# A language-model tower: second key group placed by selection matmuls, query parts stored and loaded in separate steps, half of w1 loaded early, scores 13 units behind the maxima

## The diff under test

The first score tiles are issued 13 units behind the units in place of 15. The keys of group 1 are placed into k6 as those of group 0 are: two selection matmuls and two ScalarE copies for each half of the keys; only groups 2 to 7 pass through DRAM. A query part is stored in one place of SyncE's order and loaded in a later one, in place of store, wait and load together. Four of w1's eight pieces are requested during the embedding, ahead of the loop, and the sums of their absolute values run before the first scores. The projections beside the steps, and the clipping of w1, have new steps. From step 116 the two score tiles of a step belong to that step alone, where before they were taken in pairs of steps.

```diff
-LEAD = UNITS + 7
+LEAD = UNITS + 5
...
-W1_LOAD_AT, W1_LOAD_STEPS = 1, 3
+W1_ORDER, W1_EARLY = (4, 5, 6, 7, 0, 1, 2, 3), 4
+W1_LOAD_AT, W1_LOAD_STEPS = 2, 3
 LATER_AT = 78
 SLACK_STEPS = (4, 7)
-ABS_AT = (4, 71)
+W1_ABS_STEPS = [-11, -8, -5, -2, 7, 12, 15, 20]
+W2_ABS_AT = 71
 MEAN_AT = 3
-CLIP_FIRST, ROUND_EARLY = 39, 3
+CLIP_SLACK, CLIP_FIRST, ROUND_EARLY = (1, 5), 37, 3
...
+ALONE_AT = (STEPS - LEAD + 1) // 2 * 2
+
+
 def tick_items(k):
 
-    return [(k // 2 * 2 + h, 1 - k % 2) for h in range(2)]
+
+    return [(k, x) for x in range(ROW_TILES)] if k >= ALONE_AT else [(k // 2 * 2 + h, 1 - k % 2) for h in range(2)]
 
 
 def item_of(k, x):
 
-    return 2 * (k // 2 * 2 + 1 - x) + k % 2
-
-
-def piece_steps(first):
-
-    return [k for k in range(first, STEPS) if k % TB in SLACK_STEPS][:W_CHUNKS]
+    return 2 * k + x if k >= ALONE_AT else 2 * (k // 2 * 2 + 1 - x) + k % 2
...
+SELECTIONS, NEXT_KEYS = 2 + TILE_HEADS, 1 + TILE_HEADS
+PLACED_GROUPS = 2
...
-BESIDE = [(-1, "values", 0), (0, "query", 4), (1, "query", 5), (3, "values", 1), (4, "values", 2), (6, "values", 3),
-          (7, "values", 4), (9, "values", 5), (10, "values", 6), (12, "values", 7), (14, "query", 6), (17, "query", 7),
-          (22, "query", 8), (27, "query", 9), (34, "query", 10), (39, "query", 11), (50, "query", 12),
-          (55, "query", 13), (66, "query", 14), (71, "query", 15), (82, "query", 16), (87, "query", 17)]
+BESIDE = [(-1, "values", 0), (0, "query", 4), (1, "query", 5), (2, "keys", 0), (3, "query", 6), (4, "keys", 1),
+          (5, "query", 7), (6, "values", 1), (7, "values", 2), (9, "values", 3), (10, "values", 4), (12, "values", 5),
+          (13, "values", 6), (14, "values", 7), (18, "query", 8), (23, "query", 9), (34, "query", 10), (39, "query", 11),
+          (50, "query", 12), (55, "query", 13), (66, "query", 14), (71, "query", 15), (82, "query", 16),
+          (87, "query", 17)]
...
-                                 k_parts[:, part, half * BANK:(half + 1) * BANK]).then_inc(S.k_st[half], 16)
+                                 k_parts[PLACED_GROUPS * HD:, part, half * BANK:(half + 1) * BANK]).then_inc(S.k_st[half], 16)
...
-                    sp.dma_start(k6[rows, 1:, half * BANK:(half + 1) * BANK],
-                                 A.k_dram[half, :, :, 1:].rearrange("i d g t -> (i d) g t"),
+                    sp.dma_start(k6[rows, PLACED_GROUPS:, half * BANK:(half + 1) * BANK],
+                                 A.k_dram[half].rearrange("i d g t -> (i d) g t"),
...
-            def move_queries(i):
-
-                m, half = query_half(i)
-                sp.wait_ge(S.qk_lo, i + 1)
-                for n in range(3):
-                    to, src = store_queries(m, half, n)
+            def store_part(n):
+
+                m, half = n % QM, n // QM
+                sp.wait_ge(S.qk_lo, (FIRST_PARTS + HT * n) if n else max(FIRST_QUERIES) + 1)
+                for i in range(3):
+                    to, src = store_queries(m, half, i)
                     sp.dma_start(to, src).then_inc(S.q_st[m][half], 16)
+
+            def load_part(n):
+
+                m, half = n % QM, n // QM
                 sp.wait_ge(S.q_st[m][half], 3 * 16)
+                placed = 0 if n else TILE_HEADS * HQ
                 for x in range(ROW_TILES):
                     to, src = load_queries(m, half, x)
-                    sp.dma_start(to, src).then_inc(S.q_load[m][half], 16)
+                    sp.dma_start(to[:, placed:], src[:, :, placed:]).then_inc(S.q_load[m][half], 16)
...
             store_keys(0)
-            sp.wait_ge(S.qk_lo, max(FIRST_QUERIES) + 1)
-            for n in range(3):
-                to, src = store_queries(0, 0, n)
-                sp.dma_start(to, src).then_inc(S.q_st[0][0], 16)
+            store_part(0)
+            store_keys(1)
+            load_part(0)
             load_keys(0)
-            sp.wait_ge(S.q_st[0][0], 3 * 16)
-            for x in range(ROW_TILES):
-                to, src = load_queries(0, 0, x)
-                sp.dma_start(to[:, TILE_HEADS * HQ:], src[:, :, TILE_HEADS * HQ:]).then_inc(S.q_load[0][0], 16)
-            store_keys(1)
             load_keys(1)
+            store_part(1)
             for s in range(len(SEGMENTS)):
-                for step, kind, i in BESIDE:
-                    if kind == "query" and i % HT == HT - 1 and s == (step + UNITS - 1) // UNITS:
-                        move_queries(i)
                 place_max(s)
+
+                if s == 0:
+                    load_part(1)
+                part = s // 2 + 2
+                if part < QM * QH:
+                    (store_part if s % 2 == 0 else load_part)(part)
...
+                    for piece in W1_ORDER[:W1_EARLY]:
+                        load_piece(0, piece)
...
-                n, rest = divmod(k - W1_LOAD_AT, W1_LOAD_STEPS)
-                if rest == 0 and 0 <= n < W_LOADS:
-                    if n == 0:
+                later_piece, rest = divmod(k - W1_LOAD_AT, W1_LOAD_STEPS)
+                if rest == 0 and 0 <= later_piece < W_LOADS - W1_EARLY:
+                    if later_piece == 0:
                         pool.wait_ge(S.v_ps, TB)
                     pool.wait_ge(S.s2, 2 * k)
-                    load_piece(0, n)
+                    load_piece(0, W1_ORDER[W1_EARLY + later_piece])
...
+            def place_next(half):
+
+                act.wait_ge(S.next_selected, half + 1)
+                for x in range(ROW_TILES):
+                    rows = slice(x * TILE_ROWS, x * TILE_ROWS + PART_ROWS)
+                    act.activation(k6[rows, 1, half * BANK:(half + 1) * BANK], beside_bank("keys", half)[rows, :],
+                                   ACT.Copy).then_inc(S.next_placed, 1)
...
+                    if w + c:
+                        act.wait_ge(S.abs, w * W_CHUNKS + c)
+                    act.activation(abs_junk, chunk[piece], ACT.Abs, accum_out=abs_part[:, w, c:c + 1]).then_inc(S.abs, 1)
...
+            def next_keys(half):
+
+                for part in range(2):
+                    last = pe.matmul(beside_bank("keys", half), select[:, NEXT_KEYS, part, :],
+                                     k_parts[:, part, half * BANK:(half + 1) * BANK], start=(part == 0), stop=(part == 1))
+                last.then_inc(S.next_selected, 1)
...
                 if g == 0:
                     pe.wait_ge(S.placed, 3 * ROW_TILES)
                 elif g == 1:
+                    pe.wait_ge(S.next_placed, 2 * ROW_TILES)
+                elif g == PLACED_GROUPS:
...
-                pe.wait_ge(S.exp, item_of(k, 0) + 1)
+                pe.wait_ge(S.exp, max(item_of(k, x) for x in range(ROW_TILES)) + 1)
```

More of the change, by code:

```diff
@@ L101, in unit_place, with piece_steps @@
     return x, c // TILE_HEADS, c % TILE_HEADS
+ALONE_AT = (STEPS - LEAD + 1) // 2 * 2
 def tick_items(k):
-    return [(k // 2 * 2 + h, 1 - k % 2) for h in range(2)]
+    return [(k, x) for x in range(ROW_TILES)] if k >= ALONE_AT else [(k // 2 * 2 + h, 1 - k % 2) for h in range(2)]
 def item_of(k, x):
-    return 2 * (k // 2 * 2 + 1 - x) + k % 2
-def piece_steps(first):
-    return [k for k in range(first, STEPS) if k % TB in SLACK_STEPS][:W_CHUNKS]
+    return 2 * k + x if k >= ALONE_AT else 2 * (k // 2 * 2 + 1 - x) + k % 2
+def piece_steps(first, slack):
+    return [k for k in range(first, STEPS) if k % TB in slack][:W_CHUNKS]
 def weights_at(k, steps):
     return [(w, at.index(k)) for w, at in enumerate(steps) if k in at]
-ABS_STEPS = [piece_steps(first) for first in ABS_AT]
-CLIP_STEPS = [piece_steps(CLIP_FIRST), [STEPS - LEAD + c for c in range(W_CHUNKS)]]
+ABS_STEPS = [W1_ABS_STEPS, piece_steps(W2_ABS_AT, SLACK_STEPS)]
+CLIP_STEPS = [piece_steps(CLIP_FIRST, CLIP_SLACK), [STEPS - LEAD + c for c in range(W_CHUNKS)]]
 ROUND_STEPS = [[k - ROUND_EARLY for k in CLIP_STEPS[0]], [ROUND_LAST + 2 * c for c in range(W_CHUNKS)]]
@@ L208, in attention_semaphores @@
     S.placed = sem("selected_rows_placed")
+    S.next_selected = sem("next_keys_selected")
+    S.next_placed = sem("next_keys_placed")
     S.k_load = [sem("first_keys_loaded"), sem("other_keys_loaded")]
@@ L326, in core_programs @@
         k_parts = parts_region[:, q_size:q_size + k_size].rearrange("p (s t) -> p s t", s=2)
-        select = sb("select", [P, 1 + TILE_HEADS, 2, P], F16)
+        select = sb("select", [P, SELECTIONS, 2, P], F16)
         q6, k6 = M.q6, M.k6
@@ L365, in beside_bank @@
         def beside_bank(kind, which):
-            return banks[:, S2_BANKS[use_at[kind, which] % len(S2_BANKS)], 0:P]
+            return banks[:, S2_BANKS[use_at[kind, which] % len(S2_BANKS)], 0:BANK if kind == "keys" else P]
         def part_of(i):
@@ L515, in _ @@
                                         ).then_inc(S.gather[t], 16)
[L516 to L529, removed]
             def load_piece(w, n):
@@ L543, in load_piece @@
                                src).then_inc(S.ffn_w[w][n], 16)
+            for t in range(TB):
+                pool.wait_ge(S.p_var, t + 1)
```

(54 more changed lines are left out.)

## The program it belongs to

```python
h = W_eff[x]                                    # 4 x 1024 tokens, width 512
xn = _layernorm(h)
q, k, v = xn @ Wq, xn @ Wk, xn @ Wv             # 32 query heads, 8 key/value heads, head size 16
attn = softmax(einsum('bhqd,bhkd->bhqk', q, k) * 16 ** -0.5)
h = h + einsum('bhqk,bhkd->bhqd', attn, v) @ Wo
u = gelu(silu(bitlinear158(_layernorm(h), w1, b1)))     # 512 -> 2048, int8 activations, ternary weights
h = h + bitlinear158(layer_norm(u, ln_g, ln_b), w2, b2) # weight scale: 1 / mean(abs(w))
```

## Where the time went without the edit

| | before |
|---|---|
| time, median of 3 runs | 368.36 us (367.89 to 370.76) |
| profiled execution, time | 368.3 us |
| its span, slowest core | 366.3 us (cores 360.0 to 366.3) |
| TensorE matmul busy | 299.0 us (82%) |
| VectorE busy | 277.6 us (76%) |
| ScalarE busy | 243.9 us (67%) |
| unit maxima, VectorE (L677) | 128 x 1214 ns |
| exponentials, ScalarE (L817) | 256 x 604 ns |
| chain that ended last | PE 39%, DVE 22%, ACT 11%, issue 9%, POOL 9%, DMA 8% |

### Profiler output for the unedited kernel

One profiled execution on the slowest core, in us unless ns is written; L12 is line 12 of the kernel. 1 busy time (PEld: TensorE's weight loads), 2 busy tenths in 40 slices (PEclk: granted clock), 3 DMA queues, 4 the chain that ended last, 5 costly groups with the idle time before them and its releaser, 6 DMA issues.

```text
span 366.3 us, 6037 instructions; the slowest of 8 cores (360.0 to 366.3 us)
## 1 busy us (share of the span) xinstructions
PE 299.0 (82%) x2201; PEld 127.9 (35%) x2209; DVE 277.6 (76%) x406; ACT 243.9 (67%) x449; POOL 110.0 (30%) x153
## 2 busy tenths in 40 slices
PE   4697948999299999899899899899997875587775
PEld 3286525533023233233332222223233322263543
DVE  4663844888349989989989999879485467879991
ACT  3276200498349978988899999768654984659442
POOL 7762000011000013223200000144250198809960
PEclk9999995699869999999999999969999995869699
DMA  5950561153432102422412333300000000000001
GB/s 114 197 129 5 143 123 30 40 149 116 102 77 85 42 7 63 138 80 82 137 60 39 123 118 118 115 19 15 2 0 2 0 0 1 0 2 29 0 30 57
DMA packets 15393, 23.68 MB, mean 65 GB/s; under 512 B 3364, under 2 KB 10756, under 8 KB 14980
## 3 DMA queue, kind: packets, MB, share of 16 engines
q0 software_dynamic: 3728, 14.94, 14.1%
q1 hardware_dynamic: 11636, 8.36, 9.0%
HBM read 19.70 MB, written 3.54 MB: 63 GB/s over the span
## 4 chain that ended last, share of the span: by engine, by line
PE 39%; DVE 22%; ACT 11%; issue 9%; POOL 9%; DMA 8%; SPq 2%; ACTq 0%; DVEq 0%; POOLq 0%
PE banks L1002 10%; PE banks L1034 10%; DVE unit_max L677 7%; ACT probs L817 4%; PE banks L1263 4%; DMA q_dram<-w2q 3%; PE banks L902 3%; PE banks L1018 3%; PE banks L1527 2%; DMA k<-k_dram 2%; DVE f_ymx L1447 2%; DMA q<-q_dram 2%; PE banks L893 2%; DVE max_parts L687 1%; PE banks L1519 1%
## 5 line engine op out<-in xcount | busy, mean ns | idle before, releaser
L677 DVE TENSOR_REDUCE unit_max<-banks 128x1 f32<-128x1024 f32 x128 | 149.9, 1214 | 27.0 <-PE banks L1002 26.7
L817 ACT ACTIVATE probs<-banks 128x512 f32<-128x512 f32 x256 | 136.8, 604 | 32.8 <-PE banks L1018 31.9
L1002 PE MATMUL banks<-k,q 48*128 48x512 f16 x256 | 81.1, 409 | 15.3 <-DMA q<-q_dram 7.5
L1018 PE MATMUL banks<-q,k 50*128 50x512 f16 x256 | 84.3, 397 | 9.2 <-ACT probs L817 6.3
L1034 PE MATMUL banks<-probs,v 128*32 128x256 f32 x1024 | 84.2, 402 | 3.5 <-ACT o L823 3.5
L1034 PEld LDWEIGHTS banks<-probs,v 128*32 128x32 f32 x1024 | 20.9, 109 | 53.2 <-ACT probs L817 31.4
L1002 PEld LDWEIGHTS banks<-k,q 48*128 48x128 f16 x256 | 14.7, 95 | 59.6 <-issue 39.8
L562 POOL TENSOR_SCALAR work<-work,w_scale 128x1024 f32<-128x1024 f32 x16 | 18.6, 1160 | 46.2 <-DVE w_scale L736 27.7
L1018 PEld LDWEIGHTS banks<-q,k 50*128 50x128 f16 x256 | 18.3, 94 | 28.1 <-ACT probs L817 18.8
L542 POOL DMA_DIRECT2D work<-in_w1t x8 | 4.4, 546 | 72.6 <-PE banks L1018 72.6
L902 PE MATMUL banks<-x_own_t,wq_sb 128*128 128x128 f32 x128 | 19.2, 296 | 1.3 <-DVE attn L700 0.8
(11 more groups left out here) (179 smaller groups left out, 430.5 us busy)
## 6 DMA issues: line engine op xcount, KB each, us to landing
work<-in_w1t POOLq DMA_DIRECT2D x8, 512.0 KB, 5.0
work<-in_w2t POOLq DMA_DIRECT2D x8, 512.0 KB, 4.1
q_dram<-w2q SPq DMA_DIRECT2D x24, 64.0 KB
k<-k_dram SPq DMA_DIRECT2D x4, 336.0 KB, 5.6
q<-q_dram SPq DMA_DIRECT2D x14, 96.0 KB
wo_sb<-in_wo POOLq DMA_DIRECT2D x1, 1024.0 KB, 8.0
b_sb<-in_b POOLq DMA_DIRECT2D x1, 1024.0 KB, 6.0
ln_g_sb<-in_ln_g POOLq DMA_DIRECT2D x1, 1024.0 KB, 6.1
```

What stands on the lines that cost most here:

```text
L677: dve.tensor_reduce(unit_max[:, s % 2, c:c + 1], banks[:, bank:bank + 2, :], AXY, ALU.max).then_inc(S.s1_read, 1)
L817: act.activation(probs[:, k % SLOTS, x], score_bank(use_at["item", k, x]), ACT.Exp).then_inc(S.exp, 1)
L1002: last = pe.matmul(banks[:, S1_BANKS[n % 2] + half, :], q6[rows, queries, g * TILE_HEADS + j, a * P:(a + 1) * P], k6[rows, g, half * BANK: ...
L1018: pe.matmul(score_bank(use), k6[rows, g, kt * P:(kt + 1) * P], q6[rows, half, g * TILE_HEADS:(g + 1) * TILE_HEADS, :], start=True, stop=Tr ...
```

## Measured

New time over old: 0.9475, so faster.

The kernel after takes 349.06 us (median of 4, 347.54 to 350.73); the kernel before takes 368.89 us (median of 4) beside it. The ratio is 0.9475, 95% interval 0.9406 to 0.9544: 5.2% or 19.4 us less. Some executions fall into a slower state of part of the chip: ratios and intervals are of the others alone, medians of all.

A forecast was written before the change was run, and what follows sets the result against it. It took TensorE's in-order query-times-key units to be held by data going to DRAM and back, with low clock after each wait. Gains of 20.2 us less 6.5 us added gave 13.7 us net: 355 us, range 349 to 363.

The forecast's parts named there:

- the two main gains: TensorE's query-times-key units: keys' wait 6.7 and slow clock 3.5 us; query part's wait 7.5 and slow clock 2.5 us.
- a group of smaller terms: Added costs: 2 us at unit 8, 3 us for the first maxima, 1.5 us in the tail; 6.5 us in all.
- Keys by selection: Second group on TensorE: placing keys by selection matmuls and ScalarE copies removes 6.7 us wait and 3.5 us slow stretch.
- a new wait of unit 8 on its queries: Unit 8 needs the rest of query part 0, whose load lands near 50 us against 48: 2 us added.
- 3 us for the first maxima: First scores, 13 behind: maxima stored and loaded by about 59 us, where unit 13 is due near 56: 3 us added.
- Its measure of full speed: TensorE's units at granted clock 1.00: 7 took 8.0 us, against 13.0 us at 0.50.
- The query part: Fifth segment on TensorE: the wait for a query part, 7.5 us, and the slow clock behind it, 2.5 us, go.
- What removes that wait: Fifth segment: storing a query part one segment ahead of its load takes away the 7.5 us wait.
- The shorter lead and the tail: Scores 13 behind: 3 us added for first maxima; in the tail TensorE waits for the last maximum: 1.5 us added.
- The other side: Early w1 loads delay stores and first maxima by over 8 us each: about 373 us; slower by over 1%: chance 0.05.

## Afterwards

### Why the prediction was right in size, and where it was wrong

The main cause of the 19.4 us is that TensorE, which works in order, no longer stops twice for data that goes to DRAM and back, and that the lower clock that came with each stop is gone too. Before, it waited 5.7 to 7.1 us (by core) for the second group's keys and 6.5 to 8.5 us for a query part at the fifth segment. The clock was 1.2 GHz for 10 to 17 us around the end of the first wait and for 10 us around the end of the second. After, no wait for keys or queries is above 0.5 us. With the second group's keys put back through DRAM alone, the kernel took 5.7 us more, and the first 16 units took the 30.2 us of the kernel before again, in place of 24.0. With the third query part put back to its late place and w1 to its loads inside the loop, it took 10.8 us more, and units 16 to 40 took 44.7 us (45.3 before), in place of 36.3. The two stretches of the loop so account for about 15 of the 19.4 us. With the scores put back to 15 behind the maxima, it took 2.7 us more; that lies within the noise of the times, but the traces show it (3.5 us more from the first unit maximum to the last). That the three prices sum to 19.2 us is in part luck: each is good to about 3 us, and they were never put back together.

The prediction was 355 us with a range of 349 to 363. The time, 349.06 us, stands 0.06 us inside its lower edge: the direction and the two main gains held, that the range held is in part luck, and a group of smaller terms was mis-sized. A stage below is the time from the start of one unit maximum to that of another, units numbered from 0, as the median of the eight cores.

- **Keys by selection.** It took the wait of 6.7 us and 3.5 us of slow clock off, and put 2 us for a new wait of unit 8 on its queries and 3 us for the first maxima on: 5.2 us net. Measured from the first unit to the sixteenth: 6.1 us. Right in kind. The added waits were smaller than forecast, none at unit 8 for its queries (at most 0.5 us at unit 16) and at most 2.0 us for the maxima, and so was the saving: with the keys put back alone, the stages lost 4.4 us up to unit 8 and 1.7 us behind it, 6.1 us and not 10.2. Its measure of full speed, 7 units in 8.0 us, counts one unit that had begun before.
- **The query part.** It expected 7.5 us of wait and 2.5 us of slow clock, 10.0 us. The stages around it gained 7.1 and 2.0 us, 9.1 us. The size was right.
- **What removes that wait.** It said that storing a part one segment ahead of its load takes the 7.5 us away. The runs don't bear this step out as the reason. Besides the split, the part is now projected 11 to 12 unit steps earlier, and half of w1 is no longer in its way. With the part late and unsplit, but half of w1 still early, the wait was 1.5 to 2.0 us; with all of w1 in the loop as well it was 4.6 to 5.6 us. The early w1 loads, which the prediction only feared, carry a good part of what it credited to the split. The same loads are worth 1.1 us when the part is early: no core then waits more than 0.9 us for a query part. What the split does by itself was not tried.
- **The shorter lead and the tail.** It charged 3 us for the maxima, which belong to the front above, and 1.5 us for a wait of TensorE in the tail. This step had the wrong sign, and it is most of the miss of 6 us: from unit 40 to the end the kernel gained 4.9 us (2.5, -0.4, 1.9 and 0.9 by stage). TensorE does stop for 2.4 us on all cores, 22 us behind the last maximum, but the stretch behind that maximum is no longer; its 0.9 us lie within what the runs vary. With the lead put back to 15 the stages lost 1.7 us at units 32 to 40, 1.4 us at units 40 to 64 and 1.3 us at units 96 to 127, with 1.1 us back between. The reason that the traces name is what falls into the same step: at unit step 39 a query projection was held for 1.4 us by VectorE's reading of w1's totals, and between units 40 and 64 two small VectorE instructions were held beside a GpSimd rounding, 1.7 us together. The 1.3 us at units 96 to 127 have no name.
- **A term that was missing.** In the kernel before, four small VectorE instructions that build the maxima's rows took 1.56 to 1.66 us in place of 0.17 while GpSimd rounded a weight tile; after, none does. That is 5.7 us of VectorE time, but little of the result: three such stretches brought back (4.2 us) lengthened the stage that holds two of them by 1.2 us and the kernel by 0.6 us, within what the runs can't resolve. How the 2.5 us gained at units 40 to 64 divide between this, the lead and w1's clipping stays open, since each of the three put back alone costs that stage 1.2 to 1.4 us, 4.0 us together, and the run with the longer lead has held instructions too.
- **The other side.** It held that early w1 loads could delay the stores and first maxima by over 8 us each. The first unit maximum started at 39.1 us, against 39.5 before, and the store of the first maxima took 4.88 us. Nothing of it came, and its 373 us was not added up from terms.

The page "DMA: Bandwidth & Descriptors" of the Trainium skill (section "Latency and other measured facts") puts the access time of HBM at 0.2 us on average and 2 us under high load, and says that a lighter load makes a transfer's fixed cost smaller. The traces agree in direction only: the store of a segment's maxima, 8 KB each time, took 4.91 us in the kernel before, where the DMA engines were 35% busy from 83 to 88 us, and 1.90 us in the kernel after (from its issue at 90.53 us to the load that waits for it, at 92.43), where they were 2% busy from 88 to 92 us. But the busy share alone does not set it. In the kernel after the same store took 1.89 us with the engines 33% busy (67.5 to 69.4 us), and with the late part and w1 both put back 2.43 us at 59% (80 to 82.5 us).

### What to carry to other kernels

Price a wait with what else the DMA engines carry in that stretch, not by the one transfer: the same store and load took 7.9 us with the engines at 15 to 19%, and 11.4 us with bulk loads beside them (57% during the store, 23% during most of the load). Two edits that cost 4.5 and 1.1 us alone cost 10.8 us together. Where an in-order TensorE has no slack, a stop shows in the total, and one with which the clock falls can cost more than its length: waits of 4.6 to 5.6 us came with 8.4 us more between units 16 and 40. When the distance between two streams of a loop changes, list again what falls into the same step: one query projection that waited for a bank cost 1.4 of the 3.5 us that the longer distance added from the first maximum to the last.

### What the runs showed of the hardware

A small VectorE instruction can be held until a GpSimd one is over: 128x8 elements took 0.17 us alone and 1.56 to 1.66 us beside a rounding of 1.12 us on a 128x1024 tile, in the kernel before, and 1.57 us again where it was provoked. In the kernel before one started at 152.62 us, 0.42 us ahead of the rounding, and ended at 154.19 us, as the rounding did (154.16); with the scores put back to 15 behind, two that started just behind a rounding took 1.05 and 0.97 us. Moving the rounding by one step turned it on for three instructions on all eight cores. The page "GPSIMD Engine Reference" of the Trainium skill (section "Specifications") has the two engines share their SBUF interfaces, with contention for VectorE instructions of two SBUF inputs or in a mode that uses both ports. The trace agrees for the instruction with two inputs. One of the four held in the kernel before reads one, and took 1.66 us; no run here shows which mode it ran in.

Short stops did not always pull the clock down. With the third query part put back to its late place, a wait of 1.5 to 2.0 us came with 3.4 us of low clock on five cores and with none on three; with the keys put back through DRAM, or the query part and w1 both put back, waits of 4.5 to 6.4 us came with 6.8 to 13.7 us of it on all eight.
